# Load rings and the ring of gathered sources in a graph-network kernel

## What was changed

Three constants change. The ring of load buffers of both values stages goes from 3 to 6 chunks, that of both logits stages from 4 to 7, and the ring of gathered source rows in the second block from 28 to 16 chunks. What is computed, and the order of the work of each engine within a chunk, stay.

```diff
--- before.py
+++ after.py
@@ -43,7 +43,7 @@
 BIG = float(2.0**100)
 WIN = E // NCH
 GATHERED = 16 * 2 * CT
-AHEAD = 28
+AHEAD = 16
 COLS = 8
 PARTS, LANE = 3, 32
 
@@ -931,7 +931,7 @@
 def gat_logits(nc, block, held, a, m, b, table, fill):
 
     stage = f"gl{b}"
-    RING = 4
+    RING = 7
     back = b == 1
     order = list(reversed(range(NCH))) if back else list(range(NCH))
     with ExitStack() as ctx:
@@ -1258,7 +1258,7 @@
 def gat_values(nc, block, held, m, b, table):
 
     stage = f"gv{b}"
-    RING = 3
+    RING = 6
     onward = b == 0
     with ExitStack() as ctx:
         def bufs(name, n, *shape, dt=F32):
```

## The computation

```python
def gatv2(x, src, dst, ea, Wl, Wr, We, att, bias):
    xl = (x @ Wl).reshape(N, H, C)          # N = 50000, H = 4, C = 64
    xr = (x @ Wr).reshape(N, H, C)
    ee = (ea @ We).reshape(-1, H, C)
    f = leaky_relu(xl[src] + xr[dst] + ee, 0.2)
    logits = einsum('ehc,hc->eh', f, att)
    m = segment_max(logits, dst)
    a = exp(logits - m[dst])
    alpha = a / segment_sum(a, dst)[dst]
    out = segment_sum(xl[src] * alpha[:, :, None], dst)
    return out.mean(axis=1) + bias

for i in range(2):
    h = relu(graph_norm(x, batch, w[i], b[i], ms[i]))
    x = gatv2(h, src, dst, ea, Wl[i], Wr[i], We[i], att[i], bias[i])
```

## Baseline

| what | us |
|---|---|
| median of 3 runs | 3280.52 (3279.3 to 3289.38) |
| the profiled execution | 3284.52 |
| its span | 3282.8 |
| TensorE matmul busy | 1873.7 (57%) |
| VectorE busy | 1308.1 (40%) |
| ScalarE busy | 816.9 (25%) |
| GpSimd busy | 1557.1 (47%) |
| mean granted TensorE clock | 0.745 of full speed |

### Its profile

How to read it: one execution, slowest core, us unless ns; L and a number is a source line. 1 busy time by engine, 2 the same in 40 slices (tenths; PEclk the granted TensorE clock), 3 DMA queues, 4 the chain that set the end, 5 groups by cost and what they waited for, 6 DMA issues and landing times. The chain is left out here.

```text
span 3282.8 us, 25521 instructions
## 1 busy us (share of the span) xinstructions
PE 1873.7 (57%) x6368; PEld 952.5 (29%) x6368; DVE 1308.1 (40%) x1680; ACT 816.9 (25%) x1214; POOL 1557.1 (47%) x1491
## 2 busy tenths in 40 slices
PE   2247986627777654666555457734443553332986
PEld 2246332202222233111111112214441212332655
DVE  8643432153333334222222365526772112332456
ACT  3224653300000002443444200002221222110444
POOL 7677777604444447741000037754336775776000
PEclk8569998758887857777777779866666665555988
DMA  5546322312222233211001134437762221011538
GB/s 212 157 158 215 89 77 61 50 48 79 82 85 84 86 116 115 55 47 37 33 33 33 36 97 134 133 120 282 299 257 75 51 52 28 29 33 32 201 139 278
DMA packets 163440, 347.24 MB, mean 106 GB/s; under 512 B 48369, under 2 KB 80185, under 8 KB 163217
## 3 DMA queue, kind: packets, MB, share of 16 engines
q1 hardware_dynamic: 94670, 210.10, 19.1%
q10 hardware_dynamic: 21970, 83.44, 7.0%
q0 software_dynamic: 46704, 52.62, 6.9%
HBM read 239.15 MB, written 112.69 MB: 107 GB/s over the span
## 5 line engine op out<-in xcount | busy, mean ns | idle before, releaser
L906 POOL DMA_INDIRECT edge_channels<-table_x,gidx x400 | 381.3, 953 | 139.8 <-issue 137.7
L1023 PE MATMUL bank<-edge_channels,wself 128*128 128x512 f32 x400 | 302.5, 900 | 223.4 <-ACT edge_channels L1073 219.5
L1409 POOL DMA_INDIRECT table_dy<-gv_out,sidx x200 | 196.5, 983 | 488.1 <-DVE gv_out L1362 428.5
L1409 POOL DMA_INDIRECT table_x<-gv_out,sidx x200 | 196.5, 982 | 342.2 <-ACT gv_out L1392 291.1
L1308 PE MATMUL bank<-gv_weighted,wout 128*64 128x512 f32 x400 | 247.0, 750 | 183.2 <-DVE gv_weighted L1347 183.1
L927 POOL DMA_INDIRECT gs_rows<-table_x,gidx x200 | 193.6, 968 | 128.5 <-issue 59.7
L1347 DVE TENSOR_TENSOR gv_weighted<-bank,gv_alpha 128x1024 f32<-128x1024 f32 x100 | 121.9, 1219 | 306.3 <-issue 238.7
L1409 POOL DMA_INDIRECT table_mean<-em_out,sidx x200 | 201.4, 1007 | 88.1 <-issue 61.7
L1636 POOL DMA_INDIRECT eh_gathered<-table_h,gidx x200 | 188.7, 944 | 71.1 <-issue 62.3
L1123 DVE TENSOR_TENSOR_SCAN gl_spread<-gl_goes_back,gl_spread,edge_channels 64x512 f32<-64x512 bf16 x49 | 62.9, 1283 | 380.1 <-DMA gl_goes_back<-goes_back_row 380.0
L1031 PE MATMUL bank<-gl_difference,wedge 80*128 80x512 f32 x400 | 199.0, 620 | 0.0
(11 more groups left out here) (242 smaller groups left out, 3509.6 us busy)
## 6 DMA issues: line engine op xcount, KB each, us to landing
gv_alpha<-alpha_row SPq DMA_DIRECT2D x400, 128.0 KB, 2.8
h_sum<-in_x SPq DMA_DIRECT2D x13, 960.0 KB, 4.7
table_x<-h_out ACTq DMA_DIRECT2D x13, 960.0 KB, 3.7
gb_rows<-table_x ACTq DMA_DIRECT2D x13, 960.0 KB
table_x<-gb_next ACTq DMA_DIRECT2D x13, 960.0 KB, 8.6
ts_rows<-table_x ACTq DMA_DIRECT2D x13, 960.0 KB, 4.7
df_second<-table_x SPq DMA_DIRECT2D x13, 960.0 KB
df_first<-table_x SPq DMA_DIRECT2D x13, 960.0 KB
```

The source lines that it names most:

```text
L906: pool.indirect_dma_start(m["HT"][:, at:at + C], None, m["T"][0][:, :], bass.IndirectOffsetOnAxis(ap=m["gidx"][:, t, side:side + 1], axis= ...
L1023: nc.tensor.matmul(z_bank[i % 2][f][:, :], m["wself"][:, f * P:(f + 1) * P], chunk(i), start=True, stop=False, skip_group_check=True).then ...
L1409: pool.indirect_dma_start(table[:, :], bass.IndirectOffsetOnAxis(ap=m["sidx"][:, t:t + 1], axis=0), OE[k][:, j, :], None, bounds_check=N - ...
```

## Timing with the edit

Faster: a run takes 14.7% less time than it did.

The kernel takes 2798.16 us (median of 4 runs, 2795.12 to 2805.47), against 3279.91 us for the kernel before in 4 runs beside it: a ratio of 0.8529, 95% interval 0.8506 to 0.8552. That is 482 us less, inside the forecast range of 2795 to 2905 us and 42 us under its likeliest value.

The account below looks back on a forecast made before the run. Small loads' round trips were taken to bound the second logits and first values stages, GpSimd the other two. 3280 - 290 (logits) - 150 (values) = 2840 us, range 2795 to 2905.

Parts of the forecast that it names:

- The wait ahead of the mask's scan: Second logits stage: VectorE's 382.2 us, 47 waits of about 8.1 us, is a small load's round trip and should vanish.
- The unlabelled wait ahead of the first values stage's weighting: First values stage: VectorE's 236.5 us, 40 waits of about 5.9 us without releaser, is the loads and should vanish.
- 5.6 us a chunk and 290 us less: Second logits stage: pace falls from 11.4 to 5.6 us a chunk, 50 x 5.8 = 290 us less.
- 5.8 us a chunk and 165 us less: First values stage: pace falls from 9.1 to 5.8 us a chunk, 50 x 3.3 = 165 us less, counted as 150.
- The floor of 5.4 us: First values stage: next limit read from the second values stage, 92 scatters in 125 us, 5.4 us a chunk.
- a margin of 0.4 us: First values stage: 5.8 us a chunk was taken, over the 5.4 us read for scatters and for TensorE at full clock.
- The 15 us taken off for filling and draining: First values stage: of the 165 us gain only 150 us were counted, for filling and draining.
- The shorter ring of sources: Source gathers: costs nothing, as only some 15 chunks are gathered when logits begin and a gather takes about 5.1 us a chunk.
- The first logits stage and the second values stage: The other two edge stages: bound by GpSimd, they stay as they are, with no gain counted.
- The strongest way to the other side: TensorE granted only the lower clock, both stages near 10 us a chunk, sixteen-chunk ring adds stalls: 3295 us; slower 0.02.

## Review

### Why the prediction was right, and where its sizes were off

**The main cause: two loops through a load's round trip were opened.** In the second logits stage VectorE had waited 382.2 us in all for a mask row (it tells a backward scan where a destination ends), and in the first values stage 236.5 us for the weights of the chunk. With the deeper rings of load buffers both waits went; the logits stage took 301 us less and the values stage 181 us less, which is the 482 us of the change.

Before, the second logits stage went round one loop for every chunk. The timeline of the kernel before shows one turn of it (start and length in us, engine, line, and in brackets the idle time before):

```profile
1569.94 0.68 ACT L1095 ACTIVATE gl_logits_row<-bank,lin 96x512 f32<-96x512 f32 x1 [0.32 <-PE bank L1040]
...
1570.65 0.92 SPq L990 DMA_DIRECT2D logits_row<-gl_logits_row  x3
...
1571.61 0.32 SPq L970 DMA_DIRECT2D gl_difference<-in_ea16T  x1
...
1571.97 0.45 SPq L972 DMA_DIRECT2D gl_goes_back<-goes_back_row  x1
...
1575.81 1.29 DVE L1141 SCALAR_TENSOR_TENSOR gl_apart<-bank,gl_self 128x512 f32<-128x512 f32 x2
...
1582.32 0.68 ACT L1095 ACTIVATE gl_logits_row<-bank,lin 96x512 f32<-96x512 f32 x1 [1.19 <-PE bank L1040]
```

A chunk's logits are copied out, then SyncE issues three stores, then the next loads. The mask lands 2.5 us after its issue (the median of 50), at about 1574.5 us, and only then does VectorE scan it, 1.28 us. VectorE works in order, so what the current chunk needs from it (at 1575.81) stands behind a scan for three chunks later. From there TensorE makes the logits and ScalarE copies them, 12.4 us after the last copy; the mean turn was 11.4 us. No engine was busy throughout: in 260 us of this stage TensorE was busy for 161 us at a granted clock of 0.78, ScalarE for 103 us and VectorE for 71 us.

The first values stage had a loop of the same kind. There VectorE marks a chunk (L1367), which frees a buffer; SyncE then issues six loads into it, and the next thing that VectorE does is to weight the chunk (L1347) that these loads bring. One turn in the timeline of the kernel before:

```profile
906.28 0.69 DVE L1367 TENSOR_TENSOR edge_channels<-bank,gv_goes_on 64x512 f32<-64x512 f32 x1
907.06 2.50 SPq L1289 DMA_DIRECT2D gv_alpha<-alpha_row  x4
...
909.61 0.60 SPq L1291 DMA_DIRECT2D gv_goes_on<-goes_on_row  x1
...
910.25 0.60 SPq L1293 DMA_DIRECT2D gv_goes_on<-last_row  x1
...
912.89 1.23 DVE L1347 TENSOR_TENSOR gv_weighted<-bank,gv_alpha 128x1024 f32<-128x1024 f32 x1 [5.92 <-issue]
```

The last load lands 2.6 us after its issue (the median of such loads), at about 912.85 us, and the weighting starts at 912.89. So the idle 5.92 us, for which the trace names no releaser, are the issue and the landing of the loads. The second values stage had the same ring of three, but its loads wait only for the scan of a chunk, which VectorE does about one chunk earlier than the mark; so that loop has slack. Once that stage was under way, its weightings waited 3.3 us in all before the change, and the deeper ring gained it nothing.

With the values ring alone at six, the mask's wait stayed at 382.2 us and the kernel took 3102.2 us. With the logits ring at seven and the source ring at sixteen, the first values stage kept its wait and the kernel took 2982.87 us. The two gains, 179 and 299 us, make up the 482 us of the change within 4 us. That the loop was the limit, and not the loads' size or their queue, is shown by load rings of five and four, one buffer more than before: the load is then issued one chunk earlier, the same round trip lies over two chunks (11.4 / 2 = 5.7 us and 9.1 / 2 = 4.6 us, near or below the next limits of 5.5 and 5.16 us; a share of the gain for each of the three buffers would have made about 3120 us), and the kernel took 2801.28 us, where the full change takes 2798.16 us. The two further buffers of each ring buy nothing that these runs show; no run deepens one ring by one buffer without the other. Nor does the mask land sooner: 2.6 us from its issue in the kernel after, 2.5 before.

The Trainium skill, "Perfetto Trace Analysis", section "Per-instruction lifecycle: what the profiler-reported window actually captures", says that on a DMA the whole movement of data falls outside the instruction's profiled window. This trace agrees: the mask load's row on the queue is 0.45 us long, and its data land 2.5 us from the issue.

**Point by point.**

- The wait ahead of the mask's scan was taken for the round trip of its load. Right: it fell from 382.2 us to 2.2 us.
- The unlabelled wait ahead of the first values stage's weighting was taken for loads too. Right: with the values ring alone at six it fell from 236.5 us to 1.6 us.
- For the second logits stage 5.6 us a chunk and 290 us less were forecast, from the pace of the first. Measured: 5.5 us a chunk and 301 us less. TensorE, 92% busy, is the nearest limit there now. The other 11 of the 42 us between the forecast and the time are here.
- For the first values stage 5.8 us a chunk and 165 us less were forecast, of which 150 were counted. Measured: 5.16 us and 181 us less. This term was mis-sized, and it holds 31 of the 42 us between the forecast and the time. The floor of 5.4 us came from the second values stage in a stretch that began at 1925 us, while its first scatter started only at 1932.0 us: its 92 scatters in the remaining 118 us are 5.13 us a chunk. On top came a margin of 0.4 us, beside a floor of about 5.4 us read for TensorE at full clock. TensorE in fact needs 4.9 us a chunk at a granted clock of 0.96 (185.94 us for 602 matmuls, 16 a chunk) and hides under GpSimd's four scatters of 0.98 us with their gaps of 0.30 us, 5.1 us. These 0.65 us a chunk are the 31 us. The 15 us taken off for filling and draining came out about right for another reason: over the whole stage the kernel before took 8.8 us a chunk (438.7 us for 50), less than the 9.1 us of the stretch that was read.
- The shorter ring of sources was said to cost nothing. Right: alone, it left the kernel at 3281.31 us, a ratio of 1.000 (0.9991 to 1.001), though GpSimd's wait for a free buffer grew from 52.7 to 187.2 us.
- The first logits stage and the second values stage were said to be bound by GpSimd and to stay. Right: in the first logits stage TensorE waited 47.8 us for gathers before and 47.4 us after, and the scatters of the second values stage took 257.5 us before and 258.1 us after.
- The strongest way to the other side was that TensorE's denser work is granted only the lower clock, so that both stages stay near 10 us a chunk. The traces show the reverse: once the idle gaps were gone, the granted clock rose from 0.78 to 0.99 in the second logits stage and from 0.82 to 0.96 in the first values stage, where 1.00 is the 2.4 GHz level. So the waits had also made the work longer: TensorE's busy time a chunk in the second logits stage fell from 7.1 us (161.22 us for 364 matmuls, 16 a chunk) to 5.1 us (229.95 us for 724).

The mean of 0.78 hides where the clock was low. Three stretches of the turn above, before the change (us, then the busy time of TensorE, its weight loads, VectorE, ScalarE and GpSimd, then the clock): TensorE idle, then at work after the wait, then later in the turn.

```profile
1574.00:1575.00 1.00, 0.00 (x0) 0.00 (x0) 0.51 (x1) 0.00 (x0) 0.00 (x0) 1.00 0.42 156
...
1578.00:1579.00 1.00, 1.00 (x2) 0.34 (x1) 0.17 (x1) 0.27 (x1) 0.00 (x0) 0.50 0.00 0
...
1583.00:1584.00 1.00, 1.00 (x3) 0.33 (x2) 0.00 (x0) 0.00 (x1) 0.00 (x0) 1.00 0.03 8
```

The clock was at 1.00 when TensorE sat idle and at 0.50, the 1.2 GHz level, while it worked after the idle 4.6 us. The matmuls that come right after the wait (L1023) got faster with the change, and those that come late in the turn (L1031) did not. Each line's count, busy us and mean ns in the second logits stage, before and then after:

```profile
L1023 PE MATMUL bank<-edge_channels,wself 128*128 128x512 f32 x200 | 180.6, 1057 | 223.3 <-ACT edge_channels L1073 219.5 <-DVE gl_apart L1141 3.7
...
L1031 PE MATMUL bank<-gl_difference,wedge 80*128 80x512 f32 x200 | 99.9, 622 | 0.0
```

```profile
L1023 PE MATMUL bank<-edge_channels,wself 128*128 128x512 f32 x200 | 101.0, 629 | 25.9 <-DVE gl_apart L1141 21.9 <-ACT edge_channels L1073 3.8
L1031 PE MATMUL bank<-gl_difference,wedge 80*128 80x512 f32 x200 | 99.1, 618 | 0.0
```

The Trainium skill, "TensorE: Matmul & The Clock Gate", section "HAM oscillation — how this bites in real kernels", tells of a kernel whose TensorE falls back to the lower clock in each wait for a load. The second logits stage agrees with it: in stretches of half a microsecond the clock fell to the lower level 47 times between 1289 and 1839 us, nearly once in each of its 50 turns, and once within the stage after the change. The first values stage agrees only in part: before, the clock fell 28 times in 50 chunks, about every second wait.

### What to carry to other kernels

Where an engine waits for a small load in every chunk, follow the load back to the wait that lets it be issued: if that wait ends only when a recent chunk is done, the pace is the round trip divided by the chunks that it spans. One more buffer can then be enough (11.4 to 5.5 us a chunk here), and further ones bought nothing. The floor that shows next is read from a stage already bound by it, in a stretch that begins after its first instruction (5.13 us here, not 5.4), and a prefetch ring that is far ahead of its consumer can give buffers away: 28 or 16 source buffers made no difference at the old pace, and at the new pace 16 left GpSimd waiting for only 5.5 us in all. Where a small wait comes back in every chunk, look at TensorE's clock too: the matmuls right behind the wait took 1057 ns in place of 629.

### What the runs showed of the hardware

An indirect scatter from GpSimd took 982 ns in the median at a pace of 9.1 us a chunk and at 5.16 us alike, while the DMA engines' busy share in that stage rose from 0.27 to 0.42: the denser transfers did not slow its issue.
